# First attention: score matmuls over all 128 rows, with a zero-padded key tile for each head

## The diff under test

The key tile has four slots in place of two. The slot of each head holds its 64 rows in the partitions where they were, and the other 64 partitions are zeros, written once at the start. The query tile keeps both heads of a pair, so the score matmul contracts over 128 rows, of which 64 meet zeros. Each copy of a key pair out of PSUM becomes two copies of 64 partitions.

```diff
-        kT_a = sb("kT_a", [P, 2, S], F32R, ctx=ctx_a)
+        kT_a = sb("kT_a", [P, 4, S], F32R, ctx=ctx_a)
...
             g.memset(v_pad[:, :, :, :], 0.0).then_inc(const_set, 1)
-            g.wait_ge(const_set, 3)
+            g.memset(cast(kT_a[:, :, :]), 0.0).then_inc(const_set, 1)
+            g.wait_ge(const_set, 4)
...
                 a.wait_ge(a_tr, n * 4 + 2 + 1)
-                a.activation(kT_a[:, 0, :], ps[:, 1, :], ACT.Copy).then_inc(a_T_act, 1)
+                for h in range(2):
+                    half = slice(64 * h, 64 * h + 64)
+                    a.activation(kT_a[half, h, :], ps[half, 1, :], ACT.Copy).then_inc(a_T_act, 1)
...
-            v.wait_ge(const_set, 3)
+            v.wait_ge(const_set, 4)
...
                 v.wait_ge(a_tr, n * 4 + 4 + 1)
-                v.tensor_copy(kT_a[:, 1, :], ps[:, 3, :]).then_inc(a_T_dve, 1)
+                for h in range(2):
+                    half = slice(64 * h, 64 * h + 64)
+                    v.tensor_copy(kT_a[half, 2 + h, :], ps[half, 3, :]).then_inc(a_T_dve, 1)
...
             def scores(n, h):
-                hp, rows = h // 2, slice(64 * (h % 2), 64 * (h % 2) + 64)
+                hp = h // 2
                 base = 3 * (h % 2)
                 if h < 2:
-                    pe.wait_ge(a_T_act, n * 2 + 2 + 1)
-                    pe.wait_ge(a_T_dve, n * 2 + 2 + 1)
+                    pe.wait_ge(a_T_act, n * 3 + 3 + 1)
+                    pe.wait_ge(a_T_dve, n * 3 + 3 + 1)
...
-                    pe.matmul(ps[:, bank, off:off + (qt + 1) * P], qT_a[rows, hp, qt * P:(qt + 1) * P],
-                              kT_a[rows, hp, 0:(qt + 1) * P], start=True, stop=False)
+                    pe.matmul(ps[:, bank, off:off + (qt + 1) * P], qT_a[:, hp, qt * P:(qt + 1) * P],
+                              kT_a[:, h, 0:(qt + 1) * P], start=True, stop=False)
```

## What the kernel has to compute

```python
q = layernorm(q, q_gamma, q_beta)
k = layernorm(k, k_gamma, k_beta)
q = q * cos + rotate_half(q) * sin
k = k * cos + rotate_half(k) * sin
scores = scale * jnp.einsum('bhqd,bhkd->bhqk', q, k)      # hd = 16
scores = jnp.where(mask, scores, -jnp.inf)                # causal
attn = jax.nn.softmax(scores, axis=-1)
out = jnp.einsum('bhqk,bhkd->bhqd', attn, v)
...
x = x + _L0_attn_ref(_layernorm(x, axis=-1), ...)
```

## Where the time went without the edit

| what | value |
|---|---|
| time, median of 3 runs | 2851.26 us (2849.56 to 2855.53) |
| span of the profiled execution | 2851.5 us |
| TensorE busy (matmul) | 2297.2 us, 81% |
| TensorE weight loads | 1480.4 us, 52% |
| VectorE busy | 1518.9 us, 53% |
| ScalarE busy | 1255.5 us, 44% |
| GpSimd busy | 691.6 us, 24% |
| L1217, score matmuls, x256 | 124.7 us busy, 487 ns each |
| L1234, transposes of the probabilities, x640 | 129.9 us busy, 351 ns each |
| first and last start of L1217 | 178.1 and 643.5 us |

### Its profile

One profiled execution on the slowest core, in us unless ns is written; L12 is line 12 of the kernel. 1 busy time (PEld: TensorE's weight loads), 2 busy tenths in 40 slices (PEclk: granted clock), 3 DMA queues, 4 the chain that ended last, 5 costly groups with the idle time before them and its releaser, 6 DMA issues.

```text
span 2851.5 us, 35266 instructions
## 1 busy us (share of the span) xinstructions
PE 2297.2 (81%) x11230; PEld 1480.4 (52%) x11230; DVE 1518.9 (53%) x2265; ACT 1255.5 (44%) x2280; POOL 691.6 (24%) x744
## 2 busy tenths in 40 slices
PE   4459998994899999999999999999999944435992
PEld 2235555552555656565655556565656523334881
DVE  4865545453656556565646565565656447650114
ACT  1234444441555656565655556565656500001220
POOL 1223223233222313132222223131322200003223
PEclk8758777776999999999999999999999976656996
DMA  1000000001101001010101010010101020005882
GB/s 50 0 1 0 0 0 0 0 0 30 43 24 45 26 27 44 24 48 24 48 24 48 24 47 24 30 42 24 48 24 48 2 75 0 0 0 189 306 304 95
DMA packets 75130, 127.51 MB, mean 45 GB/s; under 512 B 7520, under 2 KB 59360, under 8 KB 69216
## 3 DMA queue, kind: packets, MB, share of 16 engines
q1 hardware_dynamic: 66944, 71.65, 8.0%
q0 software_dynamic: 8160, 55.54, 5.4%
HBM read 116.95 MB, written 10.22 MB: 45 GB/s over the span
## 4 chain that ended last, share of the span: by engine, by line
PE 52%; issue 18%; DVE 15%; ACT 6%; DMA 3%; POOL 2%; SPq 1%; DVEq 1%; ACTq 0%; POOLq 0%
PE ps L1342 12%; PE ps L1315 10%; PE ps L1290 8%; PE ps L1393 4%; PE ps L1217 4%; PE ps L1219 3%; ACT q_dup L690 3%; PE ps L1505 3%; DVE q_dup L939 2%; PE ps L1245 2%; DVE k_st L949 2%; DMA ys<-sorted_y 2%; DVE nmax L916 2%; PE ps L1402 2%; PE ps L1234 2%
## 5 line engine op out<-in xcount | busy, mean ns | idle before, releaser
L497 POOL TENSOR_SCALAR prob<-prob,rinv 128x1536 f32<-128x1536 f32 x256 | 396.1, 1547 | 1168.8 <-DVE rinv L921 1168.8
L1315 PE MATMUL ps<-k_st,q_dup 128*128 128x512 f32 x1536 | 465.6, 422 | 62.9 <-DVE k_st L949 51.8
L916 DVE TENSOR_REDUCE nmax<-ps 128x1 f32<-128x1536 f32 x256 | 448.0, 1750 | 74.4 <-PE ps L1315 58.3
L671 ACT ACTIVATE prob<-ps,nmax 128x1536 f32<-128x1536 f32 x256 | 394.8, 1542 | 205.1 <-DVE nmax L916 205.1
L1342 PEld LDWEIGHTS ps<-ident,prob 128*128 128x128 f32 x3072 | 362.2, 141 | 188.6 <-issue 100.5
L1342 PE MATMUL ps<-ident,prob 128*128 128x128 f32 x3072 | 445.4, 277 | 10.2 <-ACT probT L682 8.1
L682 ACT ACTIVATE probT<-ps 128x512 f32<-128x512 f32 x512 | 288.5, 595 | 316.0 <-PE ps L1342 316.0
L1393 PE MATMUL ps<-probT,v_b 128*64 128x512 f32 x1536 | 343.7, 596 | 0.2 <-DVE probT L931 0.2
L1315 PEld LDWEIGHTS ps<-k_st,q_dup 128*128 128x128 f32 x1536 | 261.2, 190 | 136.7 <-DVE k_st L949 69.2
L931 DVE COPY probT<-ps 128x512 f32<-128x512 f32 x256 | 177.0, 692 | 280.1 <-PE ps L1342 280.1
L939 DVE SCALAR_TENSOR_TENSOR q_dup<-ps,q_dup 64x512 fp32r<-64x512 f32 x128 | 88.1, 689 | 245.1 <-ACT q_dup L690 242.1
(11 more groups left out here) (194 smaller groups left out, 2877.6 us busy)
## 6 DMA issues: line engine op xcount, KB each, us to landing
memT<-in_ctxT SPq DMA_DIRECT2D x32, 1024.0 KB, 5.6
wq_s<-in_b_wq SPq DMA_DIRECT2D x32, 128.0 KB, 2.1
wk_s<-in_b_wk SPq DMA_DIRECT2D x32, 128.0 KB, 2.3
wm_s<-in_b_wm SPq DMA_DIRECT2D x32, 128.0 KB, 2.5
wv_s<-in_b_wv SPq DMA_DIRECT2D x32, 128.0 KB, 5.5
wo_s<-in_b_wo SPq DMA_DIRECT2D x32, 128.0 KB, 2.1
sorted_y<-zeros SPq DMA_DIRECT2D x1, 2944.0 KB, 11.1
ys<-sorted_y SPq DMA_DIRECT2D x23, 128.0 KB, 3.0
```

The source lines that it names most:

```text
L497: g.tensor_scalar(prob[:, u % NPROB, :], prob[:, u % NPROB, :], rinv[:, u:u + 1], 1.0, ALU.mult, ALU.mult)\
L671: a.activation(prob[:, u % NPROB, :], ps[:, 3 * (u % 2):3 * (u % 2) + 3, :], ACT.Exp, bias=nmax[:, u:u + 1], accum_out=rsum[:, u:u + 1]).t ...
L916: v.tensor_reduce(nmax[:, u:u + 1], ps[:, 3 * (u % 2):3 * (u % 2) + 3, :] .rearrange("p a n -> p (a n)"), AX, ALU.max, negate=True).then_i ...
L1315: last = pe.matmul(ps[:, 3 * (u % 2) + c, :], q_dup[:, h, part, qt * P:(qt + 1) * P], k_st2[:, h, c * 512:(c + 1) * 512], start=part == 0, ...
```

## Expected

The prediction took TensorE to set the pace in the first attention. Shorter score blocks save 6.7 us per quad, of which 6.0 us were kept, 96 us over 16 quads, giving 2755 us, range 2725 to 2800 us.

## Timing with the edit

The edit saved 3.7% of the run time.

The changed kernel takes 2746.98 us (median; 2743.39 to 2749.62), against 2850.41 us beside it. The ratio is 0.9626, with a 95% interval of 0.9607 to 0.9646: 103 us or 3.7% faster. The profiled execution has a span of 2742.7 us.

What follows compares the result with a forecast made beforehand.

Steps and rivals of the forecast that it cites:

- The slow pitch comes from the change of row count: First attention's score blocks: 64-row matmuls between 128-row masks each take 0.17 us more; 128 rows throughout hides it again.
- a weight load that isn't hidden: Score blocks of the first attention: a weight load of about 0.18 us shows where the row count changes.
- The prediction's rival: Score blocks: alternating two weight tiles into one bank sets the pitch; added copies cost 0.6 us per quad, 2861 us; slower 0.03.
- The size of a block: A score block in the first attention: about 1.15 us, from 2.4 us at the full clock, 3.7 us at clock 0.50.
- The fourth block of a quad: Last of a quad's four score blocks in the first attention: falls from 3.7 to about 1.4 us.
- The added copies have room: One more copy each on ScalarE and VectorE per quad: both engines have room before the next scores.
- the sum: Four score blocks per quad save 6.7 us, all on TensorE's path; 6.0 us kept, 96 us over 16 quads.
- Denser blocks should not make that worse: Granted clock, which fell to 0.50 in the middle of score blocks: denser blocks should not worsen it; no gain counted.

## Afterwards

### Why the prediction came out right, and where its sum did not hold

**The cause.** The kernel became 103 us faster because the matmuls of a score block no longer change their row count from one to the next. That acts in two parts of about equal size: the blocks are shorter (2.36 us to 1.12 us at the full clock), and TensorE, whose score matmuls now follow each other closely, is granted a higher clock (0.70 to 0.83 in the 50 us windows of 250 to 500 us before, 0.90 to 0.97 after). With every matmul of the changed block made twice, a block took 2.19 us again, and the kernel 2796.16 us. So making the blocks long again costs 49 us (2796.16 less 2746.98); 57 us of gain stay (2853.49 less 2796.16), of which the remaining 0.17 us per block explains at most 11. The two add up to 106.5 and not 103 us, because the kernel before had a median of 2853.49 us beside this run and 2850.41 us beside the changed kernel. No run separates what lifts the clock, the closer matmuls or the missing changes themselves. In the doubled kernel, which has more matmuls in its blocks and as few changes as the changed one, the clock was 0.97, against 0.90 to 0.97.

**"The slow pitch comes from the change of row count" held.** With the mask matmuls cut to 64 rows as well, and nothing else changed, the span from a block's first start to its last fell from 2.10 to 1.07 us, and the kernel took 2755.77 us. With the 64-row scores kept and the matmuls only reordered, so that the row count changes four times in a block and not eight, a block took 1.68 us and the kernel 2806.45 us (median; 2789.91 to 2807.9). Per change this is 0.155 us (2.36 less 1.12, over eight) and 0.14 us (1.68 less 1.12, over four). The Trainium skill, "TensorEngine Tiling (Array Packing)", section Key Properties, says that changing the tiling mode drains the engine; these times agree. The prediction called it a weight load that isn't hidden, and the weight loads show this: before, the load for a mask matmul began at the same time as the matmul (447.54 us), and after the change 0.24 us ahead of it (403.95 against 404.19), under the running score matmul. A load that has to wait until the engine has drained would look the same: the runs fix the price of a change, not whether the load or the drain makes it up. The prediction's rival, that two weight tiles alternating into one bank are slow in themselves, is refuted: in the changed kernel they still alternate, with a pitch of 0.29 and 0.06 us.

**The size of a block held.** It was put at about 1.15 us and measured 1.12 us. The 512-column matmul came at 0.29 us where 0.25 was taken, and the mask behind it at 0.06 us where 0.11 was taken. The fourth block of a quad, put at about 1.4 us, took 1.12 us too (416.24 to 417.36), at the full clock.

**"The added copies have room" held.** With the copies and the clearing in, and the scores still over 64 rows, the time was that of before, with a ratio of 1.0002 (0.9982 to 1.0022).

**The step that failed is the sum: that nearly all of the blocks' saving lies on the path.** It took 6.0 of 6.7 us per quad from shorter blocks, 96 us. The blocks alone are worth about half of that: lengthening all four by 1.07 us, 4.3 us per quad, cost 49.2 us over 16 quads, 3.1 us per quad. Where the clock was full in both kernels it was 3.3 us: from one weighing to the next 21.4 us (428.30 to 449.72) with the change and 24.7 us (390.58 to 415.28) with its blocks doubled. The rest of a shorter block becomes waiting: the chain of waits shows the exponentials rising from 7.7% to 24.9% and the row maxima from 7.9% to 13.1%. After the change TensorE waits for ScalarE in places where it did not before:

```profile
ACT prob_a L623 <- DVE nmax_a L862: 60.5, 37, 3.7
...
PE ps L1239 <- ACT probT_a L630: 24.4, 38, 1.2
...
PE ps L1258 <- ACT oT_a L634: 16.2, 12, 1.4
...
PE ps L1222 <- ACT prob_a L623: 7.0, 12, 0.6
```

These rows (who waited for whom, us in total, times, longest) are of 260 to 540 us. The output projection (L1258) waits for ScalarE's copy, and the score matmuls (L1222) for its exponentials; in the whole first attention the score matmuls waited 25.9 us for them, against 0.3 us before. ScalarE itself has less idle time: its exponentials waited 60.5 us for the maxima in 280 us, against 123.7 us in 380 us before.

**The other failed step is the clock.** "Denser blocks should not make that worse" gave the clock no gain outside the blocks. It brought about as much as the blocks. Of the clock's gain the prediction held only the part inside its fourth block, which it took as 3.7 us to 1.4 us. Work that the diff doesn't touch gained most plainly: the 32 matmuls of the weighing took 4.50 us in a quad where the clock was 0.50 and 2.36 us at the full clock. In the kernel before with its matmuls reordered, a quad of the same instructions took 24.2 us in a stretch with a clock of 0.93 and 27.3 us in one with 0.74, 3.1 us for the clock alone, which over 16 quads would be 50 us. The Trainium skill, "TensorE: Matmul & The Clock Gate", section What's actually happening, says that the throttled state is the default and that activity lifts it. The traces agree: before, the clock fell in the second of two neighbouring score blocks, in which TensorE waited for no other engine (at 449.2 us), and again at the fourth block, behind waits of 0.66 and 0.86 us (462.9 us); with the doubled, dense blocks it was 0.97 in every 50 us window of 250 to 500 us. TensorE's busy time alone does not tell this: of these 250 us it was 226 us at a clock of 0.77 before and 196 us at 0.94 after, with 1064 and 1431 matmuls.

So the total of 2755 us came close, 8 us above the measured 2747, since two errors cancelled: too much for the blocks, nothing for the clock outside them.

**Where the gain is not complete.** From the first to the last start of a score matmul the first attention lost 114.5 us (178.1 to 643.5 before, 178.6 to 529.5 after), which is more than the 109 us between the two spans. About 4 us are given back in the expert layers: from the first to the last start of the second layer's matmuls it took 179.6 us before and 183.9 us after. The kernel with only the copies added, whose total time was that of before, had 183.4 us there, and the three other variants 181.1 to 184.9 us, so this isn't a price of the faster scores; what sets it was not found out.

### What to carry to other kernels

Look at starts, not durations, where matmuls of different row counts stand one beside another: each change cost about 0.14 to 0.16 us here, more than a 128-column matmul (0.11 us). Padding the contraction with zeros took all of it away, and putting matmuls of one row count behind each other halved the number of changes. Where the granted clock is below 1.0 in a stage that TensorE bounds, closer matmuls can also speed up the ones that nobody touched, as they did here, so price a change in such a stage twice: once for the shorter work at its own clock, once for the clock of everything around it. And when blocks on the pacing engine shrink, credit only part of it: here 3.1 to 3.3 of 4.3 us, about three quarters of a block's length, showed in the time, because the next engine's chain took part of the path.

### What was not expected of the hardware

With all matmuls of the blocks over 64 rows, the second head's block began before the first head's had ended. The two heads lie in rows 0 to 63 and 64 to 127:

```profile
414.55 0.29 PE L1217 MATMUL ps<-kT_a,qT_a 64*128 64x128 f32 x1
...
415.02 0.39 PE L1217 MATMUL ps<-kT_a,qT_a 64*128 64x384 f32 x2
...
415.31 0.45 PE L1217 MATMUL ps<-kT_a,qT_a 64*128 64x256 f32 x2
...
416.26 0.64 PE L1245 MATMUL ps<-probT_a,v_pad 128*32 128x512 f32 x4
```

A row's shape is that of its first matmul alone: the x2 at 415.02 is the first head's 384-column score matmul together with the second head's 128-column one. Both blocks took 1.71 us (414.55 to 416.26), where a block alone takes 1.1 us and two 128-row blocks take 2.3 us (403.13 to 405.42). The Trainium skill, "TensorE: Matmul & The Clock Gate", section The mechanism, says that matmuls on different row groups overlap. The trace agrees, with 0.6 us saved in the pair. In the kernel before, with 128-row masks in between, no overlap shows.

Padding to 128 rows made the score matmuls no slower than 64-row ones: 1.06 us against 1.07 us from a block's first to its last start. And the clock followed how closely the matmuls stood more than the rows in use: 0.85 to 0.90 with 64-row blocks, 0.90 to 0.97 with padded ones, 0.70 to 0.83 with the mixed ones. Whether the last few hundredths between the first two come from the rows or from the gaps is open.
